# Attention with a mixture of experts: group 0's maxima in two halves, its units in another order, comb's turns two pairs apart

## The chip, the cores and the metric

One core of one Trainium2 chip runs the whole program. The metric is device time in microseconds (us) of one execution, taken as the median of several runs.

## The reference, cut to what matters

```python
xn = layernorm(x)                       # x: 2 batches x 1024 tokens x 128
q = rope((xn @ Wq + bq) in 16 heads of 8);  k, v = the same in 4 groups of 8 (rope on k)
scores = where(causal, q k^T / sqrt(8), -inf)
attn = softmax(scores) @ v;  a = attn @ Wo + bo
gout = xn @ Wg.T;  top 2 of 8 experts, w = softmax of the two
f = sum over the two of w * ((silu(xn W1 + b1) * (xn W2 + b2)) W3 + b3)
out = x + a + f
```

## The kernel before

The attention works in 8 groups (2 batches x 4 groups of heads, four heads each). For every group the scores are computed twice. The first time (`score_pair` on TensorE, `score_unit` on VectorE) only the row maxima are wanted: a unit is 512 columns of scores in one PSUM bank, VectorE reduces it, with the causal mask for a unit with a diagonal (a custom instruction and a small read of its accumulator, L851) and without it otherwise (L854). There are 36 units, that is 18 pairs, per group. The 32 columns of maxima are turned (`turn_maxima`), split into three bf16 parts by five small VectorE instructions (`maxima_rows`, L867 to L875), and stored by DMA as three extra rows of the operand `qs`, so that the second computation of the scores (`prob_pair`, L1261) gives score minus maximum. ScalarE exponentiates it into `pt` (L724), GpSimd zeroes what lies above the diagonal (`mask`, L595), and TensorE multiplies with v (`pv`, L1302).

From the first exponential on all engines follow one written order, a loop over q = 0 to 145 with q = 18 n + p: n is the group whose exponentials run, p its pair. In step q TensorE issues the pair's `prob_pair`, then the score pairs that `SCORES_AT[q]` names (of the group or the two groups ahead), then `WORK[q]`: a product with v, an expert tile's two stages (`up`, `down`; 39 tiles of 128 tokens), a turn of a batch of gathered tokens (`x`), a turn of outputs, of maxima, or a piece of the q projection for the second batch (`q`, `qr`: L1235 on TensorE, L983 and L985 on VectorE; then three rounds of `part_q`, L1001, on VectorE and `round_q`, L760, on ScalarE). `prob_pair` waits for the exponentials of the pair before, since the two banks 0 and 1 hold one pair. The scores go through a ring of PSUM banks (`RING`); `score_pair` waits until VectorE has freed the bank.

Ahead of the loop stands a stretch with scores alone: all 18 pairs of group 0, the maxima of group 0, the turn of `comb` (the experts' shares, L1357) and 5 pairs of group 1 (`FIRST_LEAD`). Between the units VectorE also does the choice of the experts (`choose`, the nine steps that `GATE_STEPS` counts, one per unit), v (`take_v`, L1026), the routing (`route`, nine steps, which end with `rows_placed`, L1148) and the shares (`shares`). GpSimd adds up how many tokens each expert has (L668 to L676), and then scatters the 2048 tokens' rows twice to their experts' places: 32 indirect DMAs (`scatter_rows`, L612), of which `SCATTERS_FIRST` stand ahead of the loop and the others in it by `SCATTER_AT`. SyncE gathers the sorted rows once all 32 have landed (at q = 16 in its order), and the first expert tile comes at q = 22.

```python
    at, todo = {None: todo[:FIRST_LEAD]}, todo[FIRST_LEAD:]
    ...
                if p == 0:
                    pe.wait_ge(m_loaded, 16 * 2 * PARTS * (n + 1))
                if n + p:
                    pe.wait_ge(exp_done, n * UNITS + 2 * p)
```

Of the kernel before, what the change touches and what calls it, by code (L numbers as in the profile page):

```python
# [30 lines left out]
ALU = mybir.AluOpType  # L31
# [89 lines left out]
assert len(S_UNITS) == UNITS  # L121
PAIRS = UNITS // 2

FIRST_LEAD, EXTRA_AT = 5, (14,)
# [30 lines left out]
def _work():  # L155
# [3 lines left out]
    for q in range(LAST_AT + 2):  # L159
# [17 lines left out]
        if p == MAX_AT and n + 1 < NG:  # L177
            w.append(("max", n + 1))
# [27 lines left out]
RING = [("s", 0, u) for u in range(UNITS)] + [("max", 0)] + [("s", 1, u) for u in range(2 * FIRST_LEAD)]  # L206
for _q in range(LAST_AT + 2):
    for _m, _k in SCORES_AT.get(_q, ()):
        RING += [("s", _m, 2 * _k), ("s", _m, 2 * _k + 1)]
    RING += [_w for _w in WORK[_q] if _w[0] in ("x", "out", "max", "q", "qr", "bias", "turn", "project")]  # L210
# [3 lines left out]
FIRST_RING, SECOND_RING, USUAL_RING, LAST_RING = (2, 3, 0, 1, 4, 5), (2, 3, 4, 6, 7), (2, 3, 4), (2, 3)  # L214
# [12 lines left out]
GATE_STEPS, ROUTE_STEPS, SHARE_STEPS = 9, 9, 5  # L227
TAKE_V_AT, ROUTE_PE_AT, ROUTE_AT, SHARES_AT = 9, 7, 17, 27
# [19 lines left out]
def attention_and_experts(nc, x, pack, const, wa, wd, zrow, out):  # L248
# [5 lines left out]
    with ExitStack() as ctx:  # L254
# [11 lines left out]
        junk = sb("junk", [P, 5, 512])  # L266
# [15 lines left out]
        mx = sb("mx", [P, 2, HPG, TB])  # L282
# [21 lines left out]
        taken = sb("taken", [P, 2, NTB, E])  # L304
# [9 lines left out]
        past = sb("past", [1, TILES, E])  # L314
# [10 lines left out]
        wv = sb("wv", [P, 2, 2, P])  # L325
        h_part = sb("h_part", [P, 2, 2 * P])
# [96 lines left out]
        STACK_DMAS = 4  # L423
# [18 lines left out]
        def _(sp):  # L442
            def load_stack(m):
# [85 lines left out]
            for m in (1, 2):  # L529
                load_stack(m)  # L530
            load_maxima(0, (0,))
            sp.wait_ge(owners_known, 1)
            for j in range(3):
                load_expert(j)
            for q in range(LAST_AT):
                n, p = divmod(q, PAIRS)
                if p == 0 and n and n + 2 < NG:
# [8 lines left out]
                if q == PAIRS - 2:  # L546
# [11 lines left out]
                if p == MAX_AT + 1 and n + 1 < NG:  # L558
# [19 lines left out]
        def _(pool):  # L578
# [60 lines left out]
            pool.memset(upto[:, :, :], 1.0)  # L639
            link(pool.memset(later[:, :], -1.0))  # L640
# [911 lines left out]
```

## Time and profile before

| | us |
|---|---|
| median of 3 runs | 359.38 |
| the three runs | 359.38, 362.26, 356.46 |
| the profiled execution, its own time | 354.74 |
| its span, first to last instruction | 353.0 |
| busy in it: TensorE matmul | 287.7 (81%) |
| VectorE | 287.8 (82%) |
| ScalarE | 225.2 (64%) |
| GpSimd | 181.4 (51%) |

The rows in the section before the prediction come from this one execution; their times are microseconds from its first instruction. PE is TensorE, PEld its weight loads, DVE VectorE, ACT ScalarE, POOL GpSimd, SP SyncE; SPq and ACTq are DMAs issued by those engines. A bracket at the end of a row is the idle time of the engine just before it and who ended it. An instruction can begin before the one ahead of it on its engine has ended, so the pitch of two starts is a better price than the duration.

### The profile page before, as it was taken

The page shows a single profiled execution, that of the slowest core. Times are in us where ns is not written, and L with a number is a line of the kernel's source. Part 1 is how long each engine was busy: PE and PEld are TensorE (multiplying, and loading weights), DVE is VectorE, ACT ScalarE, POOL GpSimd, SP SyncE. Part 2 cuts the span into 40 slices and gives each one's busy share as a digit, 9 for nine tenths or more (in the row PEclk, how much of TensorE's full clock was granted, in tenths as well). Part 3 has the DMA queues.
Part 4 walks back from the last instruction along what each step waited for, and adds up shares of the span by engine and source line. Part 5 has one row for each costly group of instructions (what it writes and reads, how often), then busy time and mean ns, then how long its engine had stood idle before and what let it go on. Part 6 is the DMA issues. An engine that isn't in the chain of part 4 may idle for free.

```text
span 353.0 us, 7816 instructions
## 1 busy us (share of the span) xinstructions
PE 287.7 (81%) x2315; PEld 141.7 (40%) x2315; DVE 287.8 (82%) x972; ACT 225.2 (64%) x499; POOL 181.4 (51%) x282
## 2 busy tenths in 40 slices
PE   0896432678766998999899989998999999988984
PEld 0462200212222553555355545554544554543432
DVE  2787999786999889889988989899989998721692
ACT  1564000256549677888787778877878688756870
POOL 9200306737773334875487547654766486634020
PEclk9995555657999899999999999999999999998999
DMA  8997311331127522644264325452635152002722
GB/s 251 252 191 211 110 65 38 102 103 46 48 57 201 173 69 64 168 134 121 63 193 133 104 80 177 125 137 59 194 102 162 30 159 64 19 11 67 189 59 59
DMA packets 39008, 40.54 MB, mean 115 GB/s; under 512 B 4949, under 2 KB 29013, under 8 KB 38839
## 3 DMA queue, kind: packets, MB, share of 16 engines
q1 hardware_dynamic: 36455, 35.29, 37.2%
q0 software_dynamic: 2272, 4.67, 4.0%
q8 instruction: 19, 0.31, 0.3%
q10 hardware_dynamic: 240, 0.08, 0.2%
q14 instruction: 22, 0.18, 0.2%
HBM read 27.61 MB, written 12.23 MB: 113 GB/s over the span
## 4 chain that ended last, share of the span: by engine, by line
PE 65%; DVE 16%; ACT 9%; issue 7%; DMA 1%; POOL 1%; DVEq 0%; ACTq 0%; POOLq 0%
PE bank L1302 16%; PE bank L1327 12%; PE bank L1261 11%; ACT pt L724 8%; PE bank L1227 8%; PE bank L1345 5%; DVE mx_a L854 4%; DVE junk L851 3%; PE bank L1312 2%; PE bank L1281 1%; DVE pt L851 1%; DMA xs<-in_x 1%; PE bank L1364 1%; PE bank L1386 1%; PE bank L1424 1%
## 5 line engine op out<-in xcount | busy, mean ns | idle before, releaser
L724 ACT ACTIVATE pt<-bank 128x512 f32<-128x512 f32 x288 | 156.2, 596 | 59.2 <-PE bank L1261 48.9
L851 DVE CUSTOM_DVE_ANT_0 junk<-bank,cn 128x128 f32<-128x128 f32 (+2 forms) x224 | 97.1, 486 | 6.1 <-PE bank L1227 4.4
L854 DVE TENSOR_REDUCE mx_a<-bank 128x1 f32<-128x512 f32 x128 | 82.3, 681 | 8.3 <-PE bank L1227 7.0
L1302 PE MATMUL bank<-pt,vt 128*32 128x512 f32 (+3 forms) x768 | 81.6, 514 | 3.8 <-ACT o_t L728 2.3
L1227 PE MATMUL bank<-ks,qs 48*128 48x512 bf16 (+3 forms) x384 | 61.1, 359 | 19.8 <-DVE mx_a L854 12.5
L595 POOL TENSOR_SCALAR_AFFINE_SELECT pt<-pt 128x512 f32<-128x512 f32 x64 | 41.3, 656 | 67.9 <-ACT pt L724 67.4
L1261 PE MATMUL bank<-qs,ks 51*128 51x512 bf16 (+3 forms) x336 | 50.7, 340 | 16.9 <-ACT pt L724 15.6
L605 POOL TENSOR_TENSOR h_part<-th,wv 128x256 f32<-128x256 f32 x39 | 28.2, 724 | 36.7 <-ACT th L743 36.6
L1327 PE MATMUL bank<-xg_t,w_up 128*128 128x128 f32 x312 | 45.8, 290 | 0.0
L1261 PEld LDWEIGHTS bank<-qs,ks 51*128 51x128 bf16 x336 | 13.0, 94 | 73.3 <-ACT pt L724 61.1
L1327 PEld LDWEIGHTS bank<-xg_t,w_up 128*128 128x128 f32 x312 | 38.4, 194 | 9.9 <-issue 9.9
L619 POOL DMA_INDIRECT outputs_by_token<-y,xg x39 | 39.2, 1005 | 6.0 <-issue 5.6
L612 POOL DMA_INDIRECT rows_by_expert<-xn,row_i x32 | 31.0, 968 | 21.3 <-DVE row_i L1148 12.2
L1227 PEld LDWEIGHTS bank<-ks,qs 48*128 48x128 bf16 x384 | 19.8, 98 | 41.6 <-DVE mx_a L854 22.7
L734 ACT ACTIVATE zz<-bank,w_up 128x128 f32<-128x128 f32 x78 | 24.6, 371 | 9.7 <-PE bank L1327 9.7
L1302 PEld LDWEIGHTS bank<-pt,vt 128*32 128x32 f32 x768 | 17.2, 110 | 33.3 <-issue 27.4
L607 POOL TENSOR_TENSOR hh<-h_part,wv 128x256 f32<-128x256 f32 x39 | 28.4, 729 | 3.1
L900 DVE SCALAR_TENSOR_TENSOR wv<-bank,w_up,zz 128x128 f32<-128x128 f32 x78 | 23.6, 344 | 5.3 <-ACT zz L734 5.3
L1345 PE MATMUL bank<-w_down,hh 128*128 128x128 f32 x156 | 24.0, 276 | 0.0
L791 ACT COPY comb_t<-bank 8x512 f32<-8x512 f32 x4 | 2.0, 570 | 30.3 <-issue 30.3
L1345 PEld LDWEIGHTS bank<-w_down,hh 128*128 128x128 f32 x156 | 20.5, 192 | 0.4 <-issue 0.4
L743 ACT ACTIVATE th<-zz 128x256 f32<-128x256 f32 x39 | 16.3, 419 | 0.0
(147 smaller groups left out, 285.4 us busy)
## 6 DMA issues: line engine op xcount, KB each, us to landing
w_up<-in_wa SPq DMA_DIRECT2D x39, 258.0 KB, 2.6
w_down<-in_wd SPq DMA_DIRECT2D x39, 128.0 KB, 2.5
q_rows<-q_part SPq DMA_DIRECT2D x12, 256.0 KB, 5.1
qs<-q_rows SPq DMA_DIRECT2D x14, 192.0 KB
xg<-rows_by_expert SPq DMA_DIRECT2D x13, 193.5 KB, 3.2
rows_by_expert<-blank SPq DMA_DIRECT2D x3, 645.0 KB, 15.7
cn<-in_const SPq DMA_DIRECT2D x1, 1796.0 KB, 10.6
ks<-k_rows SPq DMA_DIRECT2D x14, 96.0 KB
```

What stands on the lines that cost most here:

```text
L595: ins = pool.affine_select(out=v, in_=v, compare_op=ALU.is_ge, fill=0.0, base=0, pattern=[[0, HPG], [1, P]], channel_multiplier=-1)
L607: pool.tensor_tensor(hh[:, j % H_RING, :, :].rearrange("p f c -> p (f c)"), h_part[:, j % 2, :], w, ALU.add)\
L612: pool.indirect_dma_start(x_dram, bass.IndirectOffsetOnAxis(ap=row_i[:, k, i:i + 1], axis=0), xn[:, i, :], None).then_inc(scattered[k][i / ...
L619: pool.indirect_dma_start(y_dram, bass.IndirectOffsetOnAxis(ap=rows, axis=0), y[:, j % Y_RING, :], None)\
L724: nc.scalar.activation(pt[:, g % 4, at:at + 512], p_bank(n, u)[:, :], ACT.Exp).then_inc(exp_done, 1)
L851: ins = dve.tensor_tensor_reduce(left[:, c:c + w], src, cnc("mask")[:, 512 - w:512], 1.0, MASKED, ALU.add, ALU.max, dst)
L854: ins = dve.tensor_reduce(dst, src, AX_X, ALU.max)
L1227: mm = pe.matmul(d[:, c:c + w], qs[rows, slot, q0:q0 + P], ks[rows, slot, s0:s0 + w], start=True, stop=True)
L1261: mm = pe.matmul(p_bank(n, u)[:, c:c + w], ks[rows, slot, j * P:(j + 1) * P], qs[rows, slot, q0:q0 + w], start=True, stop=True)
L1302: mm = pe.matmul(o_bank[32 * h:32 * (h + 1), t0 - 512 * x:t0 - 512 * x + w], vt[:, n, j, :], pt[:, (n * STEPS + s) % 4, at:at + w], start= ...
L1327: mm = pe.matmul(up_bank[:, P * i:P * (i + 1)], w_up[:, slot, P * i:P * (i + 1)], tok, start=True, stop=True)
L1345: mm = pe.matmul(down_bank[:, 0:D], hh[:, j % H_RING, f, :], w_down[:, j % W_RING, D * f:D * (f + 1)], start=(f == 0), stop=(f == 1))
```

## The change

1. **Halves of group 0.** The units of group 0 come in a new order (`FIRST_S_UNITS`): the 12 that give all maxima of the first 512 tokens come first. After the seventh pair (`HALF_TURN_AT` 6) TensorE turns 16 columns of maxima (`turn_half(0)`), VectorE splits them, and SyncE and ScalarE store them. The other half is turned at q = 2 (`SECOND_HALF_AT`). The first five pairs of exponentials (`HALF_EXPS`) wait for the first half alone. For this the two halves of `qs` are laid out apart (`q_column`), and the load of a group's q rows becomes two DMAs instead of one per half of the partitions.
2. **Where the loop begins.** The loop starts after 14 score pairs (`FIRST_PAIRS`) instead of 23. `SCORES_COUNT` gives how many pairs each q takes: 28 in q = 0 to 17, four of them group 0's. At the end of q = 17 both kernels have done 42 score pairs.
3. **Smaller pieces of VectorE and GpSimd.** The running count of tokens per expert is one scan on VectorE (`tensor_tensor_scan`) instead of ten GpSimd instructions; v is two instructions instead of eight; `choose` has two steps more beside the units (11), the routing comes three units earlier, the shares move behind the first units of group 1.
4. **Comb's turns** go from ahead of the loop to q = 7, 9, 11 and 13, through the experts' `down_bank`.
5. **Later in the order:** the second batch's q (`Q1_MAKE_AT` 13, 14 to 20, 24; parts at 16, 18, 20 to 28, 32, 36), the maxima of group 1 (13 to 14), the sorted rows' load (16 to 19), the first batch of tokens (20 to 24) and the first six expert tiles (q = 22 to 35 to q = 25 to 35); four scatters ahead of the loop instead of 12; one stack load (group 4's) six pairs later.

```diff
-FIRST_LEAD, EXTRA_AT = 5, (14,)
+HALF_UNITS, HALF_TURN_AT, FIRST_PAIRS = 12, 6, 14
+HALF_EXPS = 5
+SCORES_COUNT = {0: 2, 1: 2, 2: 0, 3: 3, 4: 3, 6: 2, 8: 2, 10: 2, 15: 2, 17: 2}
...
+FIRST_S_UNITS = sorted(S_UNITS, key=lambda unit: unit[0][1] > 3)
...
-VISIT_AT = {1: (4, 7, 9, 11, 15, 17)}
+VISIT_AT = {1: (7, 9, 11, 13, 15, 17)}
-Q1_MAKE_AT, Q1_PART_AT, Q1_ROUND_AT = {13: 0, 14: 1}, {16: 0, 18: 1, 20: 2}, {17: 0, 19: 1, 21: 2}
+Q1_MAKE_AT, Q1_PART_AT, Q1_ROUND_AT = {20: 0, 24: 1}, {28: 0, 32: 1, 36: 2}, {29: 0, 33: 1, 37: 2}
...
-FIRST_RING, SECOND_RING, USUAL_RING, LAST_RING = (2, 3, 0, 1, 4, 5), (2, 3, 4, 6, 7), (2, 3, 4), (2, 3)
+FIRST_RING, SECOND_RING, THIRD_RING, USUAL_RING, LAST_RING = (2, 3, 0, 1, 4, 5), (2, 3, 4, 5), (2, 3, 4, 6), (2, 3, 4), (2, 3)
+SECOND_FROM, THIRD_FROM = RING_AT["s", 0, 20], RING_AT["half", 1]
...
+        def load_half(eng, x, z):
+
+            eng.wait_ge(mrow_done, x + 1)
+            for c in range(PARTS):
+                r = HALF * z + M_ROW + c
+                eng.dma_start(qs[r:r + 1, 0, T * x:T * (x + 1)], mrow[TB * z:TB * (z + 1), c, :]).then_inc(m_loaded, 16)
...
+                if q == SECOND_HALF_AT + 1:
+                    load_half(act, 1, 1)
...
+            def turn_half(x):
+                dst = ring_fill(("half", x))
+                if x:
+                    pe.wait_ge(mx_done, 1)
+                else:
+                    pe.wait_ge(r_free, RING_AT["s", 0, HALF_UNITS - 1] + 1)
...
                 if n + p == 0:
                     pe.wait_ge(minus_first, 16)
-                    pe.wait_ge(comb_kept, 3)
-                if p == 0:
-                    pe.wait_ge(m_loaded, 16 * 2 * PARTS * (n + 1))
+                    pe.wait_ge(r_free, max(RING_LAST[0], RING_LAST[1]) + 1)
+                    pe.wait_ge(m_loaded, 16 * 2 * PARTS)
+                if (n, p) == (0, HALF_EXPS):
+                    pe.wait_ge(m_loaded, 2 * 16 * 2 * PARTS)
```

The place where the exponentials begin, on TensorE. Before, from group 0's last scores on; `cn,mx` is the turn of the maxima, `cn,comb` that of comb, `qs,ks` the scores of `prob_pair`, `ks,qs` those for the maxima:

```order
L1227 MATMUL bank<-ks,qs 128x256 x4
L1241 MATMUL bank<-cn,mx 32x128
L1357 MATMUL bank<-cn,comb 8x128 x12
L1227 MATMUL bank<-ks,qs 128x512 x6
L1357 MATMUL bank<-cn,comb 8x128 x4
L1227 MATMUL bank<-ks,qs 128x512 x4
L1261 MATMUL bank<-qs,ks 128x512 x2
L1227 MATMUL bank<-ks,qs 128x512 x2
```

The changed kernel on TensorE, from the seventh score pair (just ahead of the first half's turn) to the second half's turn:

```order
L1276 MATMUL bank<-ks,qs 128x512 x2
L1293 MATMUL bank<-cn,mx 16x128
...
L1276 MATMUL bank<-ks,qs 128x512 x4
L1321 MATMUL bank<-qs,ks 128x512 x2
L1276 MATMUL bank<-ks,qs 128x512 x4
L1321 MATMUL bank<-qs,ks 128x512 x2
L1276 MATMUL bank<-ks,qs 128x512 x2
L1276 MATMUL bank<-ks,qs 128x128 x2
L1276 MATMUL bank<-ks,qs 128x384 x2
L1321 MATMUL bank<-qs,ks 128x384 x2
L1321 MATMUL bank<-qs,ks 128x128 x2
L1293 MATMUL bank<-cn,mx 16x128
```

The first `qs,ks` now stands behind 14 pairs of scores and one small turn, where 23 pairs and all of comb's turns stood ahead of it; the last four pairs of group 0 lie between the exponentials.

The second batch's q on VectorE. Before, from group 1's last maxima on; `mrow` and `mres` are the split of the maxima, `y_second` is the space that the q projection uses:

```order
L860 TENSOR_TENSOR mx<-mx_a,mx_b 128x4x4
L854 TENSOR_REDUCE mx_a<-bank 128x1 x2
L867 CAST mrow<-bank 32x128
...
L875 CAST mrow<-mres 32x128
L983 SCALAR_TENSOR_TENSOR y_second<-bank,pk,cn 128x512
L985 SCALAR_TENSOR_TENSOR y_second<-bank,pk,cn 128x512
L854 TENSOR_REDUCE mx_a<-bank 128x1 x4
L983 SCALAR_TENSOR_TENSOR y_second<-bank,pk,cn 128x512
L985 SCALAR_TENSOR_TENSOR y_second<-bank,pk,cn 128x512
```

The changed kernel on VectorE, from q = 20 (two pairs into group 1's exponentials) to the second projection at q = 24:

```order
L1028 SCALAR_TENSOR_TENSOR y_second<-bank,pk,cn 128x512
L1030 SCALAR_TENSOR_TENSOR y_second<-bank,pk,cn 128x512
L887 TENSOR_REDUCE mx_a<-bank 128x1 x4
L930 RECIPROCAL rl<-bank 128x16
L936 TENSOR_TENSOR on<-bank,rl 128x4x32
L887 TENSOR_REDUCE mx_a<-bank 128x1 x4
L952 COPY xg_t<-bank 128x384
L1028 SCALAR_TENSOR_TENSOR y_second<-bank,pk,cn 128x512
L1030 SCALAR_TENSOR_TENSOR y_second<-bank,pk,cn 128x512
```

The four instructions are the same; they stood behind the maxima of group 1 and now stand in group 1's own exponentials, four pairs apart, the second two right behind the first batch of tokens.

## Rows read from the trace of the kernel before

**Rows 1.** Windows: length, busy per engine (x instructions), TensorE clock (1.00 full), DMA.

```profile
31.94:107.75 75.81, 45.68 (x284) 14.97 (x282) 67.81 (x232) 25.05 (x48) 39.98 (x52) 0.68 0.26 78
69.90:80.30 10.40, 7.69 (x46) 1.92 (x50) 8.87 (x36) 5.80 (x11) 4.32 (x7) 0.50 0.37 107
...
83.00:94.00 11.00, 8.50 (x72) 2.79 (x70) 9.80 (x37) 7.89 (x16) 8.58 (x10) 0.98 0.16 51
...
107.17:143.50 36.33, 32.03 (x268) 15.62 (x260) 33.00 (x111) 28.34 (x63) 13.69 (x19) 0.95 0.41 116
143.50:179.00 35.50, 33.61 (x307) 17.78 (x309) 32.08 (x110) 28.27 (x68) 22.72 (x30) 1.00 0.45 132
```

**Rows 2.** Timeline, ScalarE, pairs of exponentials: start, length, instruction, idle before.

```profile
69.97 1.09 ACT L724 ACTIVATE pt<-bank 128x512 f32<-128x512 f32 x2 [1.49 <-PE bank L1261]
...
101.67 1.08 ACT L724 ACTIVATE pt<-bank 128x512 f32<-128x512 f32 x2 [3.73 <-PE bank L1261]
...
107.17 1.09 ACT L724 ACTIVATE pt<-bank 128x512 f32<-128x512 f32 x2
```

**Rows 3.** Timeline, VectorE, units of scores beside `choose` and `route`.

```profile
31.94 0.69 DVE L854 TENSOR_REDUCE mx_a<-bank 128x1 f32<-128x512 f32 x1 [0.63 <-PE bank L1227]
...
38.41 0.68 DVE L851 CUSTOM_DVE_ANT_0 pt<-bank,cn 128x512 f32<-128x512 f32 x1
...
46.36 0.28 DVE L1123 TENSOR_TENSOR full<-bank,hundreds 128x128 f32<-128x128 f32 x1
...
54.45 0.67 DVE L851 CUSTOM_DVE_ANT_0 pt<-bank,cn 128x512 f32<-128x512 f32 x1
```

**Rows 4.** Timeline, VectorE, units of scores with nothing between them.

```profile
66.03 4.87 DVE L854 TENSOR_REDUCE mx_a<-bank 128x1 f32<-128x512 f32 x8 [1.77 <-PE bank L1227]
...
71.43 0.68 DVE L851 CUSTOM_DVE_ANT_0 junk<-bank,cn 128x512 f32<-128x512 f32 x1
...
72.04 0.69 DVE L851 CUSTOM_DVE_ANT_0 junk<-bank,cn 128x512 f32<-128x512 f32 x1
...
73.26 0.28 DVE L851 CUSTOM_DVE_ANT_0 junk<-bank,cn 128x128 f32<-128x128 f32 x1
...
73.95 0.28 DVE L851 CUSTOM_DVE_ANT_0 junk<-bank,cn 128x128 f32<-128x128 f32 x1
```

**Rows 5.** Timeline, group 0's maxima: from VectorE to the first `prob_pair`.

```profile
62.09 0.18 DVE L860 TENSOR_TENSOR mx<-mx_a,mx_b 128x16 f32<-128x16 f32 x1
...
62.82 0.28 DVE L867 CAST mrow<-bank 32x128 bf16<-32x128 f32 x1 [0.56 <-PE bank L1241]
...
64.29 2.14 ACTq L795 DMA_DIRECT2D qs<-mrow  x3
...
69.47 0.39 PE L1261 MATMUL bank<-qs,ks 51*128 51x512 bf16 x2
```

**Rows 6.** Timeline, the second batch's q projection on TensorE, then VectorE's share.

```profile
94.62 1.88 PE L1235 MATMUL bank<-xT,pk 128*128 128x512 f32 x4
...
99.27 1.98 PE L1235 MATMUL bank<-xT,pk 128*128 128x512 f32 x4
```

**Rows 7.** Timeline, VectorE: one projection's two steps, and the first `part_q`.

```profile
97.08 0.73 DVE L983 SCALAR_TENSOR_TENSOR y_second<-bank,pk,cn 128x512 f32<-128x512 f32 x1
97.74 0.73 DVE L985 SCALAR_TENSOR_TENSOR y_second<-bank,pk,cn 128x512 f32<-128x512 f32 x1
...
104.84 1.77 DVE L1001 TENSOR_TENSOR y_second<-y_second 128x512 f32<-128x512 f32 x2
```

**Rows 8.** Timeline, GpSimd: the first and the last of the 32 scatters.

```profile
54.22 1.15 POOL L612 DMA_INDIRECT rows_by_expert<-xn,row_i  x1 [12.21 <-DVE row_i L1148]
...
101.92 0.96 POOL L612 DMA_INDIRECT rows_by_expert<-xn,row_i  x1 [0.30 <-issue]
```

**Rows 9.** Chain of waits, TensorE at half clock: start, length, instructions.

```profile
71.11 0.65 PE bank L1261 x2
...
75.71 1.86 PE bank L1302 x8
```

More of the change, by code:

```diff
@@ L176, in _work @@
             w.append(("out", n if OUT_AT[p] == 0 else n - 1, OUT_AT[p]))
-        if p == MAX_AT and n + 1 < NG:
+        if q == SECOND_HALF_AT:
+            w.append(("half", 1))
+        if p == (MAX_AT if n else FIRST_MAX_AT) and n + 1 < NG:
             w.append(("max", n + 1))
@@ L193, in _scores @@
 def _scores():
-    todo = [(m, k) for m in range(1, NG) for k in range(PAIRS)]
-    at, todo = {None: todo[:FIRST_LEAD]}, todo[FIRST_LEAD:]
+    todo = [(0, k) for k in range(FIRST_PAIRS, PAIRS)] + [(m, k) for m in range(1, NG) for k in range(PAIRS)]
+    at = {}
     for q in range(LAST_AT):
-        n = 2 if q in EXTRA_AT else 1
+        n = SCORES_COUNT.get(q, 1)
         at[q], todo = todo[:n], todo[n:]
+    assert not todo
     return at
 SCORES_AT = _scores()
-RING = [("s", 0, u) for u in range(UNITS)] + [("max", 0)] + [("s", 1, u) for u in range(2 * FIRST_LEAD)]
+RING = [("s", 0, u) for u in range(2 * HALF_TURN_AT + 2)] + [("half", 0)]
+RING += [("s", 0, u) for u in range(2 * HALF_TURN_AT + 2, 2 * FIRST_PAIRS)]
 for _q in range(LAST_AT + 2):
@@ L209 @@
         RING += [("s", _m, 2 * _k), ("s", _m, 2 * _k + 1)]
[L210 removed]
+    RING += [_w for _w in WORK[_q] if _w[0] in ("x", "out", "half", "max", "q", "qr", "bias", "turn", "project")]
 RING_AT = {_w: _i for _i, _w in enumerate(RING)}
 assert len(RING_AT) == len(RING)
[L214 removed]
+FIRST_RING, SECOND_RING, THIRD_RING, USUAL_RING, LAST_RING = (2, 3, 0, 1, 4, 5), (2, 3, 4, 5), (2, 3, 4, 6), (2, 3, 4), (2, 3)
+SECOND_FROM, THIRD_FROM = RING_AT["s", 0, 20], RING_AT["half", 1]
 USUAL_FROM = RING_AT["s", SCORES_AT[PAIRS][0][0], 2 * SCORES_AT[PAIRS][0][1]]
@@ L473, in load_rows, with load_maxima @@
                              .rearrange("(i p) c -> p i c", p=P)).then_inc(xg_loaded[slot], 16)
-            def load_maxima(m, halves=(0, 1)):
-                sp.wait_ge(mrow_done, m + 1)
-                for z in halves:
+            def load_maxima(m):
+                sp.wait_ge(mrow_done, m + 2)
+                for z in range(2):
                     for c in range(PARTS):
@@ L1177, in _ @@
                     for u in (2 * k, 2 * k + 1):
+                        if m == 1 and SHARES_AT <= u < SHARES_AT + SHARE_STEPS:
+                            one = shares(1 + u - SHARES_AT, one)
                         score_unit(m, u)
@@ L1189, in _ @@
                         outputs(*what[1:])
-                    elif what[0] == "max":
-                        maxima_rows(what[1])
+                    elif what[0] in ("half", "max"):
+                        maxima_rows(what)
                     elif what[0] == "qr":
@@ L1481, in _ @@
                         turn_outputs(*what[1:])
+                    elif what[0] == "half":
+                        turn_half(what[1])
                     elif what[0] == "max":
```

212 lines of the change are left out of this document (116 added, 96 removed).

## The prediction, as it was made before the changed kernel ran

> **What bounds the kernel now.** I read the windows by stage first, then ScalarE's timeline for the start of each pair of exponentials, then VectorE's timeline in between. Two regimes are to be seen. From pair 36 on (the second of the two whole groups in the windows) TensorE is busy 33.61 of 35.50 us and VectorE 32.08 of 35.50 [rows 1]: no engine has room, and a group costs about 35.5 us. Before that the kernel is led by VectorE. From its first unit at 31.94 to its last score of q = 17 at 107.75 it is busy 67.81 of 75.81 us, TensorE 45.68 and ScalarE 25.05 [rows 1]. ScalarE begins its first exponential at 69.97 and that of q = 18 at 107.17 [rows 2]. So what the change can win is won on VectorE between 31.94 and 107.75: its idle time there, 75.81 - 67.81 = 8.0 us, and what is taken out of that stretch. That the exponentials start earlier is worth nothing by itself.
>
> **The first exponential.** Prices of a unit on VectorE: plain 4.87 / 8 = 0.61, masked whole 72.04 - 71.43 = 0.61, in two pieces 73.95 - 73.26 = 0.69 [rows 4] (a unit of 256 and 256 columns has as many, I take 0.69 too). Eight plain units with eight steps of choose take 38.41 - 31.94 = 6.47, so a step adds 0.20; nine route steps with nine units (eight at 0.61, one at 0.69) take 54.45 - 46.36 = 8.09, so they add 2.5 [rows 3]. The changed order then gives:
> - 14 units ahead of the first half, 6 x 0.61 + 8 x 0.69 = 9.2; 11 choose steps 2.2; the two instructions of v 0.8 (no row has them this wide: between two steps, 0.4, and the eight of before at 0.21, 1.7); the scan 0.2 (not in the trace: between a step's 0.20 and a whole unit's 0.61). From 31.94 that is 44.3.
> - The five instructions of the half: 64.29 - 62.82 = 1.5 [rows 5], taken as for all 32 columns; no row shows 16. The turn's wait is hidden, because units 12 and 13 lie behind unit 11, on which the turn waits. 45.8.
> - Ten units, of which nine with a route step: 8 x 0.61 + 2 x 0.69 + 2.5 = 8.8, so 54.6. TensorE may then fill the 14th pair and issue the first prob_pair, 0.65 each at the half clock, 1.2 GHz, that this stretch has [rows 9]: first exponential at 56, 14 us earlier than at 69.97. The scatters start where they did, near 54 [rows 8].
>
> **The second half.** Units 24 to 35 are 10 x 0.61 + 2 x 0.69 = 7.5, so 62.1. The group's maximum, its turn and the split took 64.29 - 62.09 = 2.2 [rows 5]: 64.3. ScalarE issues three of the DMAs, 2.14 [rows 5], ahead of its pair 3, so it goes on at 66.4; before, the first prob_pair stood 69.47 - 64.29 = 5.2 behind the split [rows 5], so pair 5 is free at 69.5 and its exponentials start at about 70.5. Pairs 0 to 4 cover the trip; without them it would lie open, as it does now.
>
> **To q = 18.** From 64.3 VectorE has 48 units left to the end of q = 17: 36 of group 1 (24 x 0.61 + 12 x 0.69 = 22.9), 12 of group 2 (7.3), the shares 1.3 (five short steps at 0.20 and two more instructions), group 1's maxima 1.7, one set of outputs 0.5. 33.7, so 98.0 if it never waits. The other way round: 107.75, less 8.0 idle, less the two projections (2 x 1.3) and the first part_q (1.8) that leave this stretch [rows 7], less 0.6 for v, plus 1.5 for the second split, 0.6 for its turn and 0.4 for the added steps, is 97.2. I keep 98.0. Its waits: at 1.2 GHz TensorE would need 19 us for pairs 3 to 8 (12 score pairs and 6 prob_pairs at 0.65, four products with v at 1 to 1.86 [rows 9], a comb turn 0.9) where VectorE needs 16.5, and more further on; at 2.4 GHz half. At 69.90 to 80.30 the granted clock was 0.50 with TensorE busy 7.69 of 10.40, at 83 to 94 it was 0.98 with 8.50 of 11.00 [rows 1]. In the new order TensorE has nearly no gap from pair 3 on, so I expect the full clock from some 70 us on and 2 us of waiting, between 0 and the 8.7 of the cold rival. The exponentials of q = 18 start 0.6 ahead of VectorE's last score of q = 17, as before (107.75 against 107.17): 99.4, that is 7.8 earlier.
>
> The Trainium skill ("TensorE: Matmul & The Clock Gate", Part 1) says that the half clock is the default and that sustained activity of the array releases it, a gap brings it back. The windows named above agree; by that rule alone the front of the loop would be wholly at full clock once it is dense, and the 2 us of waiting would be nearly 0.
>
> **What is given back.** The projections and the parts come in group 1, q = 20 to 32, and one part in group 2. TensorE in group 1: 32.03 + 1.88 + 1.98 = 35.9 [rows 1, 6]; VectorE: 33.00 + 2.6 + (1.8 - 1.3, the first part in, the third out) = 36.1. At the best share of either kind, 33.61 / 35.50 = 0.947 [rows 1], this takes 38.0 in place of 36.3: 1.7. Group 2 gets one part, 1.3 on VectorE, which is 90% busy there: 0.5. The six expert tiles now lie two pairs apart in 11 pairs instead of 14, while the seven pairs ahead are lighter; for this unevenness 0.8. Together 3.0, between 0.6 (VectorE's own idle takes it) and 9.8 (below).
>
> At nothing: the comb turns (four copies of ScalarE and 16 small transposes among pairs that wait for VectorE; without that cover 4 x 0.5 on ScalarE); the two extra DMAs of a stack (they are issued many pairs ahead); ScalarE's three DMAs at q = 3. The scatters: 32 at a pitch of 1.27 from 54 with six masks between them, which wait for exponentials that now come earlier; the last goes out near 103, as before (101.92 [rows 8]), and the first tokens are turned at q = 24, near 110. If they came later than that, TensorE would stand at q = 24 for the difference.
>
> **The sum.** -7.8 + 3.0 = -4.8. The profiled execution's own time of 354.74 becomes 349.9. That execution is 1.3% below the median of the runs shown, 359.38 (356.46 to 362.26), so in terms of the median I predict 354.6, 1.3% less.
>
> **The rivals.**
> - *All of it is won.* TensorE is at full clock from pair 3 and group 1 takes the moved work in its own gaps. For it: VectorE's idle is 3.3 us in group 1, TensorE's 4.3 [rows 1]. Against: in that group they wait for each other in turn. -9.8 + 1.2 = -8.6: 350.8.
> - *TensorE stays at half clock through the front.* From pair 3 at 63.7 to pair 17 it has 15 prob_pairs and 24 score pairs at 0.65, the products with v, outputs and comb: 43 us, to 106.7. For it: the 10 us at 0.50 with the array 74% busy [rows 1]. The start of q = 18 is then 0.5 us earlier, against 3.0 given back: 361.9. If the clock rises half way, the gain at q = 18 is 4 and the time 358.
> - *Slower: group 1 costs more than the front wins.* The place is q = 20 to 35. Between the two projections ScalarE stood for 3.73 us at once [rows 2], because two projection tiles hold banks of the ring while VectorE is behind. If that stall moves whole, with the parts (1.8), and each of the six tiles in 11 pairs costs a quarter of a usual pair (35.50 / 18 = 1.97) more than it does spread out (3.0), group 1 grows by 8.5 and group 2 by 1.3: 9.8 against 7.8, that is +2.0: 361.4. It decides from the point at which groups 1 and 2 are 7.8 us longer. Against: before, the second projection had two score pairs beside it; now each has one.
> - *The change does not do what it says*: the first exponential does not come before 65 because the halves' DMAs wait behind the stack load on SyncE's queue. Then pairs 0 to 4 give nothing, VectorE still saves most of its idle; 357. I hold it for unlikely: they have 8.8 us.
>
> **How the numbers follow.** Forecast (gain 3 to 7 us, 352.4 to 356.4) 0.48; all won 0.20; half clock (358 to 362) 0.14; slower 0.15; no early start 0.03. About 2% (7.2 us) is what a measurement of this kernel can tell from no change. Faster by over 2% is below 352.2: the case of all won and a little more for the runs' own spread, 0.24. Slower by over 2% is the far end of the slower rival, 0.07. Within, 0.69. The range leaves out the tails of both: 350.0 to 360.0.
>
> **What the changed profile would show.** Right: first exponential near 56; ScalarE stopped once before pair 3 until about 66; VectorE busy over 92% from 32 to 100; q = 18 at 98 to 101; granted clock near 1 from 70 on; group 1 between 37.5 and 39 us; the later groups as before. Wrong: a first exponential past 60, a clock of 0.5 at 80, ScalarE idle over 3 us at once at q = 20 or 24, or an idle stretch at q = 24 that ends with the token rows' load. A different length of groups 2 to 6 would speak against all I assume.

## The result, and the profile after

| | median us | lowest to highest |
|---|---|---|
| before | 360.91 | 355.07 to 364.84 (20 executions) |
| changed | 359.88 | 357.52 to 362.32 (20 executions) |
| the changed kernel's profiled execution | 359.53 (span 357.7) | |

The medians differ by -1.0 us; I had forecast -4.8 us, to 354.6. The ratio of times is 1.008 (95%: 1.0054 to 1.0107). It compares only the executions that lie near each kernel's fastest, and those of before reach further down, so it points the other way than the medians. Either way the change lies within 2% of no change, and the gain did not come.

The span grew from 353.0 to 357.7 us. From the page of the changed kernel, TensorE's granted clock in 40 slices (each 8.9 us):

```profile
PEclk9995555589859999999999999999999999955999
```

The half clock is to be seen in slices 4 to 8, as before, again in slice 12 (98 to 107 us), and in slices 36 and 37 (313 to 331). The windows of the changed kernel, with the columns of [rows 1]:

```profile
31.94:99.66 67.72, 40.94 (x259) 12.76 (x257) 64.22 (x228) 23.22 (x43) 34.43 (x40) 0.65 0.32 94
95.00:108.00 13.00, 11.26 (x64) 3.37 (x56) 9.04 (x36) 4.82 (x9) 5.68 (x7) 0.50 0.25 68
99.66:143.17 43.51, 39.70 (x294) 17.87 (x294) 37.43 (x116) 28.58 (x64) 16.51 (x22) 0.90 0.37 105
143.17:178.50 35.33, 32.72 (x299) 17.32 (x291) 32.31 (x109) 28.88 (x70) 21.74 (x30) 1.00 0.47 132
313.00:331.00 18.00, 16.55 (x94) 7.51 (x94) 1.91 (x4) 8.39 (x18) 6.04 (x9) 0.53 0.24 65
```

And the same two odd stretches in the kernel before, whose clock was 1.00 and 0.91 there:

```profile
95.00:108.00 13.00, 9.71 (x70) 3.05 (x68) 12.62 (x30) 6.11 (x13) 9.15 (x11) 1.00 0.24 69
313.00:331.00 18.00, 14.80 (x132) 6.48 (x132) 3.65 (x9) 12.78 (x27) 6.27 (x9) 0.91 0.41 107
```

**The front does what it should.** ScalarE's timeline of the changed kernel, pairs 0 to 5, then q = 18 and q = 36, which answers to [rows 2]:

```profile
55.40 1.08 ACT L757 ACTIVATE pt<-bank 128x512 f32<-128x512 f32 x2 [19.03 <-PE bank L1321]
57.73 1.08 ACT L757 ACTIVATE pt<-bank 128x512 f32<-128x512 f32 x2 [1.24 <-PE bank L1321]
...
63.80 1.95 ACTq L473 DMA_DIRECT2D qs<-mrow  x3
65.79 1.09 ACT L757 ACTIVATE pt<-bank 128x512 f32<-128x512 f32 x2 [4.58 <-issue]
...
71.29 1.09 ACT L757 ACTIVATE pt<-bank 128x512 f32<-128x512 f32 x2 [1.97 <-PE bank L1321]
...
99.66 1.09 ACT L757 ACTIVATE pt<-bank 128x512 f32<-128x512 f32 x2 [2.11 <-PE bank L1321]
...
142.63 1.08 ACT L757 ACTIVATE pt<-bank 128x512 f32<-128x512 f32 x2 [0.53 <-PE bank L1321]
```

The first exponential comes 14.6 us earlier and that of q = 18 stands at 99.66 in place of 107.17, 7.5 us earlier. At q = 36, where the kernel before stood at 144.04, it stands at 142.63: of the 7.5 us only 1.4 are left. GpSimd's timeline shows the same one mask after another; first the kernel before, then the changed one, each with the first mask of groups 1, 2 and 3:

```profile
109.89 1.01 POOL L595 TENSOR_SCALAR_AFFINE_SELECT pt<-pt 128x512 f32<-128x512 f32 x1 [2.79 <-ACT pt L724]
...
146.77 0.63 POOL L595 TENSOR_SCALAR_AFFINE_SELECT pt<-pt 128x512 f32<-128x512 f32 x1 [0.67 <-ACT pt L724]
...
181.28 0.63 POOL L595 TENSOR_SCALAR_AFFINE_SELECT pt<-pt 128x512 f32<-128x512 f32 x1 [0.35 <-ACT pt L724]
```

```profile
103.59 0.63 POOL L639 TENSOR_SCALAR_AFFINE_SELECT pt<-pt 128x512 f32<-128x512 f32 x1 [2.93 <-ACT pt L757]
...
145.36 0.75 POOL L639 TENSOR_SCALAR_AFFINE_SELECT pt<-pt 128x512 f32<-128x512 f32 x1 [0.83 <-ACT pt L757]
...
180.71 0.63 POOL L639 TENSOR_SCALAR_AFFINE_SELECT pt<-pt 128x512 f32<-128x512 f32 x1 [0.35 <-ACT pt L757]
```

Mask to mask, group 1 grew from 36.9 to 41.8 us and group 2 from 34.5 to 35.3; at its first mask the changed kernel was 6.3 us ahead. (The first mask belongs to q = 19. Counted from the exponentials of q = 18, which the changed kernel starts earlier still, group 1 grew from 36.87 to 42.97.) These three marks serve as a ruler below: at the third, free of what happens at the end, the changed kernel is ahead by 0.6 us. TensorE's timeline of the changed kernel shows where group 1 was hit:

```profile
98.96 0.61 PE L1321 MATMUL bank<-qs,ks 51*128 51x512 bf16 x2 [1.74 <-DVE mx_b L884]
...
99.92 1.93 PE L1363 MATMUL bank<-pt,vt 128*32 128x384 f32 x16
...
104.74 3.78 PE L1284 MATMUL bank<-xT,pk 128*128 128x512 f32 x4
...
115.14 1.98 PE L1284 MATMUL bank<-xT,pk 128*128 128x512 f32 x4
```

The same 16 products with v took 1.07 in the kernel before (1.93 here):

```profile
106.94 1.07 PE L1302 MATMUL bank<-pt,vt 128*32 128x384 f32 x16
```

The first projection took 1.88 [rows 6] (3.78 here): from 95 to 108 the clock is 0.50, the level of 1.2 GHz.

**The end.** The same matmuls near 313 us, in the kernel before and then in the changed one:

```profile
313.52 1.07 PE L1302 MATMUL bank<-pt,vt 128*32 128x512 f32 x8
314.52 1.15 PE L1364 MATMUL bank<-b_bo,comb_t 8*128 8x128 f32 x8
```

```profile
313.12 1.62 PE L1363 MATMUL bank<-pt,vt 128*32 128x512 f32 x8
314.66 2.07 PE L1429 MATMUL bank<-b_bo,comb_t 8*128 8x128 f32 x8
```

The changed kernel is 0.4 us ahead here. A `prob_pair` that the kernel before issues at 326.00 it issues at 330.33. Counted from the `prob_pair` just ahead of these rows (313.20 and 312.79), 17.5 us pass where 12.8 did: 4.7 us are lost in a stretch whose work the change doesn't touch, at a clock of 0.53.

### The profile page after: what moved, and what is told of

Read it like the earlier page. It is cut to its first block, busy times and chain, and to the rows that moved or that the text cites. A ratio compares the mean times of both kernels' runs of the same rounds, so it can differ in the third digit from the quotient of the medians.

```text
span 357.7 us, 7838 instructions
## 1 busy us (share of the span) xinstructions
PE 295.9 (83%) x2316; PEld 143.9 (40%) x2316; DVE 289.8 (81%) x973; ACT 224.8 (63%) x499; POOL 177.8 (50%) x274
## 4 chain that ended last, share of the span: by engine, by line
PE 60%; DVE 23%; issue 8%; ACT 6%; DMA 1%; DVEq 0%; ACTq 0%
PE bank L1363 15%; PE bank L1388 10%; PE bank L1321 9%; DVE junk L884 8%; PE bank L1276 7%; DVE mx_a L887 6%; ACT pt L757 5%; PE bank L1408 4%; PE bank L1373 2%; PE bank L1429 2%; PE bank L1341 2%; PE bank L1284 2%; DMA xs<-in_x 1%; PE bank L1451 1%; PE bank L1489 1%
## 5 line engine op out<-in xcount | busy, mean ns | idle before, releaser
L884 DVE CUSTOM_DVE_ANT_0 junk<-bank,cn 128x512 f32<-128x512 f32 (+3 forms) x256 | 111.3, 486 | 9.5 <-PE bank L1276 7.7
L1363 PE MATMUL bank<-pt,vt 128*32 128x512 f32 (+3 forms) x768 | 84.4, 531 | 3.3 <-ACT o_t L761 2.1
L639 POOL TENSOR_SCALAR_AFFINE_SELECT pt<-pt 128x512 f32<-128x512 f32 x64 | 40.1, 637 | 71.4 <-ACT pt L757 70.8
L1321 PE MATMUL bank<-qs,ks 51*128 51x512 bf16 (+3 forms) x336 | 52.1, 349 | 11.6 <-ACT pt L757 9.1
L656 POOL DMA_INDIRECT rows_by_expert<-xn,row_i x32 | 31.0, 968 | 50.2 <-DVE row_i L1202 41.8
L958 DVE TENSOR_TENSOR xs<-xs,bank 128x512 f32<-128x512 f32 x4 | 2.8, 688 | 15.5 <-PE bank L1429 15.5
```

The source lines that it names most:

```text
L639: ins = pool.affine_select(out=v, in_=v, compare_op=ALU.is_ge, fill=0.0, base=0, pattern=[[0, HPG], [1, P]], channel_multiplier=-1)
L656: pool.indirect_dma_start(x_dram, bass.IndirectOffsetOnAxis(ap=row_i[:, k, i:i + 1], axis=0), xn[:, i, :], None).then_inc(scattered[k][i / ...
L884: ins = dve.tensor_tensor_reduce(left[:, c:c + w], src, cnc("mask")[:, 512 - w:512], 1.0, MASKED, ALU.add, ALU.max, dst)
L1321: mm = pe.matmul(p_bank(n, u)[:, c:c + w], ks[rows, slot, j * P:(j + 1) * P], qs[rows, slot, q0:q0 + w], start=True, stop=True)
L1363: mm = pe.matmul(o_bank[32 * h:32 * (h + 1), t0 - 512 * x:t0 - 512 * x + w], vt[:, n, j, :], pt[:, (n * STEPS + s) % 4, at:at + w], start= ...
```

## The experiments

All use the same ruler: first masks of groups 1, 2 and 3 (before 109.89, 146.77, 181.28; changed 103.59, 145.36, 180.71). Executions that issue the same instructions up to there differ by up to 2.3 us at the third mark (the kernel before: 181.28, 183.54, 182.56), so a difference below that is not read from one pair of executions. Kernels 1 to 4 ran on one chip, 5 to 8 on a second, 9 to 12 on a third, 13 and 14 on a fourth; the unchanged kernel's median there was 360.5, 360.4, 362.0 and 360.4. Where medians from different chips are compared, their difference holds to about 2 us at best, and the marks are given beside it.

**1. The kernel before, once more.** No edit.

> The kernel before, unchanged, to see a second trace of it. Theory A (the last part's TensorE clock is a matter of the single execution): if this execution is slower than 354.7 by some us, its trace shows a stretch at 0.5 of the granted clock near 300 to 335 that the first trace did not have (there 1.00 at 313 to 322), about 1 us for each 2 us of it; groups 2 to 6 still take 35 to 36 us. Theory B (the half clock at 313 to 331 in the changed kernel comes from the change): this trace has the full clock there again whatever its time. Time against the kernel before: 1.00.

Measured: 360.36 us. Its windows at the end:

```profile
313.00:331.00 18.00, 15.75 (x106) 7.11 (x105) 2.27 (x4) 9.38 (x19) 6.34 (x10) 0.72 0.15 37
```

The clock is 0.72 where the first execution had 0.91, and the span 357.9 in place of 353.0. First masks at 111.63, 149.03, 183.54: of the 4.9 us 2.3 had passed by the third mark, and 2.6 came behind it (171.7 us from there to the end in the first execution, 174.4 in this one, 177.0 in the changed kernel). So a late spell at half clock is not the change's alone, and the execution of 354.74 us, against which I made the sum, was a fast one twice: in its front and at its end.

**2. The q projection back at its old place**, all else as changed.

```diff
-Q1_MAKE_AT, Q1_PART_AT, Q1_ROUND_AT = {20: 0, 24: 1}, {28: 0, 32: 1, 36: 2}, {29: 0, 33: 1, 37: 2}
+Q1_MAKE_AT, Q1_PART_AT, Q1_ROUND_AT = {13: 0, 14: 1}, {16: 0, 18: 1, 20: 2}, {17: 0, 19: 1, 21: 2}
```

> The changed kernel with the second batch's q projection and its three rounds back at q = 13, 14 and 16, 18, 20. Theory 1 (group 1 gives the 8 us back because of the moved projections): q = 18 starts 4 to 5 us later than in the changed kernel (near 103 to 104), but group 1 then takes about 37 us instead of 43.4, so the whole is 2 us faster than the changed kernel. Theory 2 (group 1 gives it back because TensorE works at half clock from 95 to 108, whatever stands there): with the two projections of 1.9 us each in q = 13 and 14 TensorE has no gap there, the clock stays near 1, and the gain is 3 to 4 us over the changed kernel. Rival 3 (the expert tiles two pairs apart are what costs): group 1 stays at 41 us or more, no gain.

Measured: 355.20 us, ratio to before 0.9905 (0.9851 to 0.9958). First masks at 106.24, 141.79, 176.30. The front wins less (3.7 us at the first mark in place of 6.3), but group 1 takes 35.6 us, 1.3 less than before, and at the third mark this kernel leads by 5.0. The gain over the changed kernel, 4.7 us in the medians, is above what either theory gave. Theory 2's condition, a clock near 1 from 95 to 108, did not come true: it was 0.61. The six expert tiles in 11 pairs, which this kernel keeps, did not make group 1 longer.

**3. Idle places of the front filled**: four spare matmuls of 128 columns, whose result nobody reads, at the end of q = 15 to 19; all else as changed.

```diff
+FRONT_FILL, TAIL_FILL = {15: 4, 16: 4, 17: 4, 18: 4, 19: 4}, {}
...
+                    for _ in range(FRONT_FILL[q]):
+                        pe.matmul(down_bank[:, 0:P], ones[:, :], cnc("cosq")[:, 0:P], start=True, stop=True)
```

> The changed kernel with 20 more fp32 matmuls of 128 columns (about 0.24 us each at full clock) into the unused down_bank, four at the end of each of q = 15 to 19; they change no result. Theory 2 (half clock from 95 to 108 costs group 1 some 4 us): the granted clock is over 0.9 from 94 to 108, the first projection at q = 20 takes 1.9 us instead of 3.8, and group 1 starts no later than 99.5 and takes 39 to 40 us: 3 to 4 us faster than the changed kernel. Theory 1 (the moved work itself): the clock is full but group 1 still takes over 42 us, no gain, or a loss of up to 2 us by the added work.

Measured: 356.95 us, ratio 0.9996 (0.993 to 1.0061). Its window, and its first projection:

```profile
95.00:108.00 13.00, 12.01 (x106) 6.53 (x102) 9.75 (x37) 5.62 (x11) 6.28 (x8) 1.00 0.26 72
```

```profile
104.63 2.22 PE L1287 MATMUL bank<-xT,pk 128*128 128x512 f32 x4
```

The clock there is 1.00, the projection takes 2.22 instead of 3.78, and group 1 takes 40.3 us, 1.5 less. So the half clock costs group 1 about 1.5 us of the 4.9, and with it gone 3.4 stay.

**4. The end filled in the same way**: three such matmuls at q = 120 to 125, all else as changed.

```diff
+FRONT_FILL, TAIL_FILL = {}, {120: 3, 121: 3, 122: 3, 123: 3, 124: 3, 125: 3}
```

> The changed kernel with 18 more fp32 matmuls of 128 columns into the unused up_bank, three at the end of each of q = 120 to 125; they change no result. Theory A (the half clock at 313 to 331 comes of TensorE's waits there, in some executions): the clock stays at 1.0 there in every run, the time is 4 to 5 us below the changed kernel's profiled 359.5 (near 355), and its spread of 357.5 to 362.3 shrinks. Rival: the added 0.75 us per pair lies on the path, since the exponentials wait for TensorE there: 0 to 3 us slower than the changed kernel.

Measured: 356.51 us, ratio 0.9946 (0.9888 to 1.0003), 3.4 less than the changed kernel: less than expected, and the spread did not shrink (354.0 to 359.0).

```profile
313.00:331.00 18.00, 15.60 (x149) 7.72 (x147) 3.16 (x7) 12.92 (x27) 6.28 (x9) 1.00 0.35 93
```

First masks at 102.36, 143.98, 179.33. The third lies 1.4 ahead of the changed kernel's, where no filler stands yet (the clock from 95 to 108 was 0.74 here by itself), so not all of the gain is the filling's: behind the third mark 175.3 us pass in place of 177.0.

**5. The kernel before with the same filling at the end.**

> The kernel before with the same 18 matmuls at the end of q = 120 to 125. Theory A (the half clock in the last part comes in some executions of either kernel and costs up to 5 us): the clock is 1.0 from 300 to 331, the median falls by 2 to 4 us from 360.5 to about 357.5, as it did for the changed kernel (359.9 to 356.5). So the change, with the last part's clock held in both, is worth 0 to 1 us. Rival: the kernel before gains nothing (360 to 361) and only the changed kernel has a clock trouble at its end; then the change in itself is a loss that the tail hides.

Measured: 358.72 us (357.84 to 359.88 over 12 executions), 1.7 less than before unfilled, ratio 1.0015 (0.9978 to 1.0052). First masks at 110.43, 148.04, 182.56. With the end filled in both, the change is worth 356.51 - 358.72 = -2.2 us, 0.6%, and the spans of the two profiled executions (354.6 and 357.0) say about the same. The filling did not hold the end at full clock here: from 313 to 331 it was 0.91, as in the first execution without it, and behind the third mark 174.4 us pass, as in kernel 1. Over all kernels, the profiled executions with the end filled took 174.1 to 176.2 us behind the third mark, those without 171.7 to 177.1: the filling narrows the end and does not make it short. They gain 3.4 and 1.7 in the medians, but whether the spell costs the changed kernel more is not shown, as kernel 4 was ahead before its fillers.

**6. The q projection at its old place, and the end filled** (2 and 4 together).

> The changed kernel with the q projection and its rounds back at q = 13 to 20, and the 18 matmuls of the tail. If the two effects add (4.7 and 3.4 us against the changed kernel's 359.9): 351.5 to 352.5. If they share a cause: 354 to 355.

Measured: 354.79 us, ratio 0.984 (0.9762 to 0.9917). The two gains of 4.7 and 3.4 did not add: the filling gave kernel 2 only 0.4. Against kernel 4 the old place of the q work is worth 1.7 in the medians and 1.4 at the third mark.

**7. Only the projections at their old place** (q = 13, 14), the parts late as changed, the end filled.

```diff
-Q1_MAKE_AT, Q1_PART_AT, Q1_ROUND_AT = {20: 0, 24: 1}, {28: 0, 32: 1, 36: 2}, {29: 0, 33: 1, 37: 2}
+Q1_MAKE_AT, Q1_PART_AT, Q1_ROUND_AT = {13: 0, 14: 1}, {28: 0, 32: 1, 36: 2}, {29: 0, 33: 1, 37: 2}
```

> As the run before, but only the projection is back at q = 13 and 14; the three rounds stay at q = 28, 32 and 36. Theory 1 (all moved VectorE and TensorE work lands in full on group 1's path): group 1 is longer than with everything early (37.6) by the two rounds in it, 1.8 + 1.3 = 3.1 us, and group 2 by up to 1.3; the whole 3 to 4 us slower than the run before. Rival (only the projections cost, since they hold two banks of the ring): group 1 is 37.6 to 38.5, the whole within 1 us of the run before.

Measured: 354.59 us (353.11 to 360.15 over 5 executions), ratio 0.9837 (0.9746 to 0.9928). First masks at 104.47, 142.67, 177.98. Against kernel 4 (102.36, 143.98, 179.33) group 1 is 3.4 shorter and the front 2.1 longer: late projections lose 1.3, no more than such fronts differ between executions. Against kernel 6 (107.25, 143.44, 177.95) the late parts add 2.0 to group 1 and 0.8 to group 2 and take 2.8 from the front: they move time and win none. I had expected group 1 to pay more than the front saves here too, which missed. That sum counted both rounds as new in group 1; two rounds stood there before as well, and only 0.5 of VectorE's work is.

**8, 9. Both fillings**: on the kernel with the q work at its old place, and on the changed kernel.

> As the run with q early and the tail's matmuls, with 20 more at the end of q = 15 to 19. If a half clock from about 95 still costs with q early (it was 0.61 from 95 to 108 there): 1 us less, near 351; if the stretch is bound by VectorE and the clock does not matter: the same within 0.5 us, or up to 1 us more, since each filler delays TensorE by 0.24 us.

> The changed kernel with both sets of fillers, q = 15 to 19 and q = 120 to 125. If the two half-clock stretches are separate losses (2.9 and 3.4 us when held one at a time, from 359.9): near 353.5 to 354.5, group 1 at 40 to 41 us. If one of the two gains was the executions' chance: 356 to 357, as with the tail's alone.

Measured: 355.19 us (354.64 to 355.9, ratio 0.9892, 0.9839 to 0.9945) and 355.38 us (354.45 to 358.79, ratio 0.9856, 0.9757 to 0.9955). Kernel 8 gained nothing over kernel 6, as in the second case expected; kernel 9 lies between its two cases. For groups 1 and 2 this pair is the clean one: the clock from 95 to 108 is 1.00 in both (at the end it is 0.91 and 0.81, so the end is not held). First masks at 106.63, 143.48, 177.98 and at 101.88, 142.16, 177.47. With the q work late the first mask comes 4.8 earlier, group 1 is 3.4 longer (40.3 against 36.9), group 2 0.8: 0.5 ahead at the third mark, 0.2 behind in the medians, no difference that can be told. Kernel 9 is the changed kernel at full clock in the front. Its third mark is 3.8 ahead of the first execution's of the kernel before and 5.1 ahead of kernel 5's, its median 3.3 below kernel 5's: most of the gain that was forecast, and most of it only with the fillers.

**10. Three early pairs in place of five**, on kernel 6.

```diff
-HALF_EXPS = 5
+HALF_EXPS = 3
```

> The changed kernel with q early and the tail's fillers, but pairs 3 and 4 wait for the second half's maxima too, so that only three pairs of exponentials run ahead of them. Theory (VectorE sets the front, the early exponentials are worth nothing by themselves): pair 3 starts 2 to 3 us later, near 69, and q = 18 and the time stay within 1 us (354.8). Rival (the head start of the exponentials is what wins): 2 to 3 us slower, about 357.

Measured: 359.57 us, ratio 1.0029 (0.9984 to 1.0073), 4.8 more than kernel 6 (5.8 at the third mark, 183.71 against 177.95), and more than the rival gave. TensorE's timeline, and VectorE's waits from 55 to 75 us:

```profile
67.53 0.61 PE L1324 MATMUL bank<-qs,ks 51*128 51x384 bf16 x4 [5.12 <-DMA qs<-mrow]
```

```profile
DVE mx_a L890 <- PE bank L1279: 5.2, 2, 4.8
```

TensorE took its matmuls in the written order: while its fourth `prob_pair` stands 5.12 us for the second half's DMAs, the score pairs behind it don't come, and VectorE stands 4.8 at once. The first five exponentials are worth what they cover of this trip.

**11. Group 1's maxima turned one q earlier** on kernel 6.

```diff
-MAX_AT, FIRST_MAX_AT, OUT_AT = 13, 14, {4: 1, 9: 0}
+MAX_AT, FIRST_MAX_AT, OUT_AT = 13, 13, {4: 1, 9: 0}
```

> The changed kernel with q early and the tail's fillers, and group 1's maxima turned at q = 13 again instead of 14. In the changed kernel SyncE issues their six DMAs from 92.8 to 97.3 and TensorE's first prob_pair of group 1 waits for them until 98.96. Theory: that wait sets q = 18, and one pair earlier buys 1 to 1.5 us over the same kernel with the turn at 14 (354.8): 353.3 to 353.8. Rival: VectorE sets q = 18 anyway: within 0.5 us of it.

Measured: 356.05 us, ratio 0.9856 (0.9781 to 0.9931), no gain over 354.79; its third mark, at 179.06, is 1.1 later than kernel 6's.

**12. The q work late in the kernel before**, with its end filled and group 4's stack load six pairs later, as changed.

```diff
-Q1_MAKE_AT, Q1_PART_AT, Q1_ROUND_AT = {13: 0, 14: 1}, {16: 0, 18: 1, 20: 2}, {17: 0, 19: 1, 21: 2}
+Q1_MAKE_AT, Q1_PART_AT, Q1_ROUND_AT = {20: 0, 24: 1}, {28: 0, 32: 1, 36: 2}, {29: 0, 33: 1, 37: 2}
+
+STACK_AT = {GROUPS - 2: 6}
```

> The kernel before with the tail's fillers and only one part of the change: the second batch's q projection at q = 20 and 24 and its rounds at 28, 32 and 36 (and group 4's stack load six pairs later, which waits for them). Theory 1 (moved work lands in full on group 1's path and leaves group 0 only in part): group 0 ends 2 to 5 us earlier than in the run before with tail fillers (358.7), group 1 takes 41 to 42 us instead of 37.5, group 2 0.8 more: 0 to 3 us slower, 359 to 361.5. Rival (the moved work is cheap, and group 1 in the changed kernel is long for another reason, the bunched expert tiles): group 1 stays below 39.5 and the whole is 2 us faster or more, 356.5.

Measured: 364.93 us, ratio 1.0108 (1.0068 to 1.0148), 6.2 more than kernel 5 (5.2 at the third mark, 187.79 against 182.56) and outside what was expected. The first mask of group 1 came at 112.54, later than the 110.43 of kernel 5, though 4.4 us of VectorE's work (2.6 and 1.8 [rows 7]) had left the front. TensorE and GpSimd:

```profile
97.58 0.38 PE L1232 MATMUL bank<-ks,qs 48*128 48x512 bf16 x2
103.79 1.93 PE L1307 MATMUL bank<-pt,vt 128*32 128x512 f32 x8 [5.83 <-POOL pt L600]
```

```profile
102.03 0.96 POOL L617 DMA_INDIRECT rows_by_expert<-xn,row_i  x1 [0.30 <-issue]
103.00 1.80 POOL L600 TENSOR_SCALAR_AFFINE_SELECT pt<-pt 128x512 f32<-128x512 f32 x3
```

The products with v of pair 14 want a mask that stands on GpSimd behind the last scatter, which goes out at 102.03. TensorE stands 5.83 us, and 1.93 in place of 1.07 behind it is the half clock again (0.66 from 95 to 108).

**13, 14. The scatters spread** over more q, so that masks get between them: on kernel 12, and on kernel 5.

```diff
-SCATTER_AT = {0: 1, 2: 1, 4: 1, 5: 2, 6: 2, 7: 2, 8: 2, 9: 2, 10: 2, 11: 2, 12: 2, 13: 1}
+SCATTER_AT = {0: 1, 2: 1, 4: 1, 5: 2, 6: 2, 7: 2, 8: 2, 9: 1, 10: 1, 11: 1, 12: 1, 13: 1, 14: 1, 15: 1, 16: 1, 17: 1}
```

> The kernel before with tail fillers and q late, as in the run before, and the scatters of the loop spread over q = 0 to 17 (one per pair from q = 9 on) instead of ending at q = 13. Theory 4 (the queue of 32 scatters, 40 us at a pitch of 1.27, holds the mask of q = 14 and so q = 16): the wait of 5.8 us for the mask is gone, the first mask of group 1 comes near 107 instead of 112.5, and the time falls from 364.9 by 4 to 5 us to about 360. Theory 1 alone (VectorE sets the front): the wait moves to VectorE's side, the time falls by less than 1.5 us.

> The kernel before with tail fillers and the scatters spread, nothing else. Theory 4: there the projections at q = 13 and 14 fill the time in which the mask waits for the scatters (TensorE waited 0.26 us for it), so both floors lie at the same place; spreading alone gives 0 to 1.5 us (358.7 to about 358). Rival (the scatters delayed the front by more, hidden in other waits): over 2 us faster, below 356.7. If the later rows make the first expert tile late: 1 to 3 us slower.

Measured: 361.99 us, ratio 1.0043 (1.0013 to 1.0073), 2.9 less than kernel 12 and less of a fall than the 4 to 5 expected; first mask 106.90 as expected, third mark 182.83, 5.0 ahead of kernel 12's. And 359.13 us, ratio 0.9997 (0.9956 to 1.0039), third mark 182.73: no better than kernel 5. So the scatters' queue bound kernel 12 but not the kernel before as it stood: there the q work hid under it. Even with the queue out of the way, late q work is no gain: the third marks are equal, and the medians of these two, which ran on one chip, are 361.99 against 359.13.

## Why the prediction was wrong

**Right in its marks up to q = 18, though not in its clock.** First exponential 56 forecast, 55.40 measured; pair 3 66.4 and 65.79; pair 5 70.5 and 71.29; q = 18 7.8 us earlier and 7.5. VectorE's waits in the front, 8.0 before, are 3.4 by its own view of the changed kernel (2 forecast):

```profile
DVE junk L884 <- PE bank L1276: 2.4, 3, 1.1
DVE mrow L912 <- PE bank L1293: 0.6, 1, 0.6
DVE mx_a L887 <- PE bank L1276: 0.4, 1, 0.4
```

In these views the comb turns and the stack's DMAs cost nothing that shows.

**The step that failed: what is given back.** I priced it at 3.0: 1.7 in group 1, 0.5 in group 2, 0.8 for unevenness. Measured: 6.1 between the exponentials of q = 18 and q = 36 (36.87 to 42.97) and 0.8 in group 2, 6.9 together, against 7.5 won; by the masks it is 4.9 and 0.8, 5.7 together, against 6.3. Two things were wrong in it. About 1.5 is the half clock, which the sum held at nothing (kernel 3). The rest, 3.4 in group 1 and 0.8 in group 2, is the moved work. The 1.7 came from a best share of 0.947 of the busier engine. That let about half of the new work (3.1 us on VectorE, 3.9 on TensorE [rows 6, 7]) vanish into idle time of 3.3 and 4.3. Where the clock from 95 to 108 is 1.00 in both (8 and 9), group 1 grows by 3.4, as much as that work, and not by 1.7. That idle time was not free room: in this group each of the two engines waits for the other. From the waits of the changed kernel, VectorE's from 100 to 144 us and TensorE's from 99.66 to 143.17:

```profile
DVE junk L884 <- PE bank L1276: 2.5, 3, 1.4
DVE y_second L1030 <- PE bank L1284: 1.0, 1, 1.0
DVE y_second L1028 <- PE bank L1284: 0.5, 2, 0.4
```

```profile
PE bank L1276 <- DVE mx_a L887: 1.6, 3, 0.8
PE bank L1276 <- DVE mx_b L884: 1.3, 1, 1.3
```

A projection goes through both, first TensorE, then VectorE, with score pairs behind it on each. That this chain is why none of the work hid is my reading; the size is measured. The unevenness cost nothing that shows: in kernels 2, 6 and 8, with the tiles as in the changed kernel, group 1 took 35.6 to 36.9 us, and 36.9 to 37.6 in the three executions of the kernel before (its own, 1 and 5).

So the q work's move, which I had entered with a gain of some 4 us in the front against 2.2 in the groups, is a wash where the front is at full clock (8 and 9) and a loss otherwise (1.7 with the end filled, 4.7 without). What wins is the rest: at the third mark kernel 2 leads the kernel before by 5.0 and kernel 6 leads kernel 5 by 4.6.

**The clock.** "Full clock from some 70 us on" failed: the stretch from 95 to 108 had 0.50 (1.00 in the kernel before). The same stretch with 20 small matmuls more had 1.00. The Trainium skill ("TensorE: Matmul & The Clock Gate", Part 1) says that activity of the array releases the half clock and idleness restores it; kernels 3 and 12 agree (1.00 with the filling, 0.66 behind a stand of 5.83 us). My account of the miss is that work moved out of the front made it shorter but also emptier for TensorE, with projections gone that were two of its longest runs of matmuls. That is argued, not shown, and two things speak against it as the whole cause: in kernel 2 the clock of that stretch was only 0.61 with both projections back, and the same instructions gave 0.50 and 0.74 (the changed kernel and 4), 0.61 and 0.79 (2 and 6), while the kernel before had 1.00 in all three executions. What sets it stays open.

**The end, not foreseen at all.** I held the later groups as before. They are, 34.5 to 34.9 us each; but at 313 to 331 a half-clock spell comes in some executions of either kernel, and cost 4.7 us in one. The sum took as its base one execution of 354.74 with little of it, and carried the difference over to the median. That execution was also the earliest of three at the third mark. So the loss of 6.9 against it is the largest of the possible comparisons: against kernels 1 and 5 the changed kernel is 2.8 and 1.9 ahead at the third mark, and not 0.6. With the end filled in both, the change gives -2.2 us and not -4.8.

**The rivals.** "Slower" named the right place, q = 20 to 35, and the right point of decision, 7.8 us; measured were 6.9, between my 3.0 and its 9.8. ScalarE did stand, but for 2.94 at most in place of its 3.73. "Half clock through the front" missed its place: the front won its 7.5, and the half clock came back at its end. Its 361.9 was nearer to the measured 359.88 than my 354.6, but not for its reason.

**"At nothing".** For the scatters the changed kernel shows no stand, the last going out at 104.38. Yet kernel 12 shows that in the order of the kernel before this queue is a floor at about 103 for pair 14, which I never put into the sum; the changed kernel, whose scatters lie further apart, did not meet it. And "that the exponentials start earlier is worth nothing by itself" was too strong: it covers the second half's trip, 4.8 us by experiment 10.

**Faster than both.** Kernels 2, 6 to 9 and 11 have medians below both, and their intervals leave out 1 (those of 3 and 4 don't). The simplest is kernel 2 (355.20), with the end filled kernel 6 (354.79) and kernel 7 (354.59), 1.6% below the kernel before. Between the last two no difference can be measured.

## What to carry to other kernels

Where two engines hand work to each other in order, price moved work at its full length on the engine that leads, not at its share of the idle time (here 3.4 us and not 1.7), unless the trace shows a stand long enough to hold the whole chain. Before you make the sum against one profiled execution, read the marks and the granted clock of a second one: here two executions of one kernel lay 4.9 us apart in their spans, more than the effect. Before you empty the stretch ahead of a queue (here 32 scatters on GpSimd), find what else stands in that queue.

## What was not expected of the hardware

- The time of an unchanged program went with its mean granted clock: of 25 executions of the kernel before, those at 0.877 took about 363.6 us, those at 0.891 about 360.7, the one at 0.908 355.2.
- A few matmuls that compute nothing of use made the kernel before steadier: without them its executions on that chip took 355.1 to 363.7 us, with 18 at the end 357.8 to 359.9. The median fell by 1.7, but no filled execution was as fast as the fastest unfilled ones, and on the changed kernel the spread stayed.
- 20 of them from q = 15 on took the stretch from 95 to 108 from a clock of 0.50 to 1.00 (kernel 3; kernels 8 and 9 had 1.00 too). Whether the fillings' gains add up can't be told: front and end together on the changed kernel gave 4.5 us where 2.9 and 3.4 stood apart, but on a chip where the unchanged kernel was 1.5 slower.
- Six DMAs of one row each took SyncE 4.53 us to issue, 0.76 each, from the timeline of the changed kernel:

```profile
92.80 4.53 SPq L524 DMA_DIRECT2D qs<-mrow  x6
```
